# Third attention of a four-layer block: steps of eight heads instead of four, loop unrolled

## The chip, the cores and the metric

One core of a Trainium2 chip (trn2) runs the whole program in one launch. The metric is the device time in microseconds (us) of one execution. The kernel before took 1252.55 us, the median of three runs (1248.08 to 1259.8). The engines are TensorE (PE; its weight loads are listed as PEld), VectorE (DVE), ScalarE (ACT), GpSimd (POOL) and SyncE (SP). Each takes its instructions in order; they meet through semaphores.

## What is computed

Four layers, each an attention-like mixer and a feed-forward part, over x of 4 batches x 256 tokens x 256 features. Everything that is changed is in the mixer of the third layer (names l2_...). Cut to what matters, it is:

```python
# 4 batches, 256 queries, 256 keys, 32 heads of 8 features, 64 context rows
q, k, v = heads(h @ Wq), heads(h @ Wk), heads(h @ Wv)      # h: normalised x
q, k = q * cos + rotate_half(q) * sin, k * cos + rotate_half(k) * sin
scores = einsum('bhqd,bhkd->bhqk', q, k) / sqrt(8) + mask
out = einsum('bhqk,bhkd->bhqd', softmax(scores), v)
a_k, a_v = heads(context @ Wk), heads(context @ Wv)
a = tanh(gate) * softmax(einsum('bhqd,bhkd->bhqk', q, a_k) / sqrt(8))
out = out + einsum('bhqk,bhkd->bhqd', a, a_v)
x = x + tanh(g) * (out.reshape(...) @ Wo)
```

All of it is in float32.

## The kernel before

The third attention runs batch by batch, each batch in two halves of 128 queries (j = 0, 1). The features of q stand on the partitions, 16 heads on each of C = 2 chunks of 128. A product can't take eight partitions of one head alone, so GpSimd writes key blocks (`l2_kdiag`) in which the keys are multiplied by a 0/1 pattern of the head's partitions; one product then gives the scores of several heads side by side.

The work is cut into *units*. A self unit is four heads x 256 keys = 1024 columns, two PSUM banks (`l2_sc[u % 2]`, so two units fit); a context unit is sixteen heads x 64 context rows. A half batch has 8 self units and 2 context units (`TU` = 10), a batch 20 (`BU`). For each unit, in this order:

- TensorE, `scores(u)` (L1742): two products of 512 columns, for self units on two groups of 64 partitions.
- VectorE, `shift(u)`: for self units four instructions of 256 columns that add the mask, write the result to `l2_prob` and keep the row's maximum (L1941), then one small sign change of the maxima (L1946); for context units a maximum (L1949) and a subtraction (L1950) of 1024 columns.
- ScalarE, `exps(u)`: four exponentials with row sums (L1861), or one of 1024 columns (L1865).
- TensorE, `turn_probs(u)`: eight 128x128 transposes, four into PSUM bank 5 (L1750) and four into bank 6 (L1754).
- ScalarE copies bank 5 out (L1871), VectorE bank 6 (L1957), into `l2_probT`; for context units ScalarE copies both.
- TensorE, `weigh(u)` (L1770; context L1775): eight products of 32 columns of spread values (`l2_vwide`), each onto one of four sets of 32 output partitions of bank 7.

A float32 product is two records (load and multiply) in the trace; a transpose is one.

`scores(u + 2)` stands ahead of the transposes of unit u. Four probability buffers (`LAG`) lie between. A context unit's sums over 64 columns are made by GpSimd in a tree of additions (`context_sums`, L1667, last step L1669). Then VectorE takes reciprocals (`inverse_sums`, L1964 to L1969), TensorE transposes them (`turn_sums`, L1784), VectorE scales the products (`scale_products`, L1974, L1976), TensorE multiplies by Wo (`result`, L1790) and VectorE adds to x (`add_result`, L1981).

Between the units of a batch the next one is prepared: `normalise` (L177 to L193, with a power on GpSimd, L199), four projections `project` (L1716), each followed by a multiplication on VectorE (`multiply`, L1924) out of the same PSUM bank 0, then at the end of the batch `project_values` (L1723) and ScalarE's `values_out` (L1847, L1850). GpSimd's `prepare` adds the rotated parts (L1633) and writes the key blocks (L1646, L1653). Keys, queries, mask and values have one buffer each, so the batch's last turn of sums and result come before the next batch's steps. The first three batches are a hardware loop, the last is written out; in the last, VectorE also rounds the next stage's weights (`f2_weights_vector`, L2150 to L2154) between units.

## Time and profile before

| what | us |
|---|---|
| median of three runs | 1252.55 |
| the profiled execution | 1253.42 |
| its span, first to last instruction | 1251.5 |
| TensorE busy | 899.1 |
| VectorE busy | 679.1 |
| ScalarE busy | 382.3 |
| GpSimd busy | 322.8 |

The busy times are of the whole program, over stages with different limits; the granted clock of TensorE over all of it was 0.821 of full speed. A wait is given with the engine and line that ended it. "Idle before" in brackets is the time that the engine stood still just before an instruction. PE durations of neighbouring records overlap, so an interval from start to start is the safer reading.

### The profile page before, as it was taken

To read this page: it belongs to the slowest core of one execution; us is meant where nothing else is said; L and a number is where in the kernel's file an instruction comes from. 1 tells how busy PE (TensorE), PEld (TensorE's weight loads), DVE (VectorE), ACT (ScalarE), POOL (GpSimd) and SP (SyncE) were. 2 spreads that over 40 slices of the span, in tenths; PEclk is the share of its full clock that TensorE was granted. 3 is DMA by queue.
4 is the path that set the end of the run, shared out by engine and by line. 5 is a ranking of instruction groups with operands and counts; after the bars stand their busy time and mean duration, and the time that the engine had idled before them with its cause. 6 is when DMAs were issued, how large, how long until landed. Compare 5 with 4: busy or idle time off the path is not lost.

```text
span 1251.5 us, 16413 instructions
## 1 busy us (share of the span) xinstructions
PE 899.1 (72%) x5314; PEld 615.3 (49%) x5314; DVE 679.1 (54%) x1762; ACT 382.3 (31%) x931; POOL 322.8 (26%) x375
## 2 busy tenths in 40 slices
PE   5888788869688865877269979799888644236661
PEld 3455454546576654775246546455445322125551
DVE  1454188732366654534346857668696787662222
ACT  1222122213011111221046766657566333111110
POOL 2100000000121110540542424405422122126773
PEclk8887699969788895898599989989899556557886
DMA  5000500000000004596400000000000910113446
GB/s 204 1 0 0 149 11 0 0 10 1 1 1 0 0 10 150 185 297 196 158 1 2 10 0 0 8 0 2 7 1 2 389 61 1 68 37 67 77 76 134
DMA packets 30562, 72.48 MB, mean 58 GB/s; under 512 B 6792, under 2 KB 17737, under 8 KB 28878
## 3 DMA queue, kind: packets, MB, share of 16 engines
q1 hardware_dynamic: 22062, 56.61, 12.9%
q0 software_dynamic: 8448, 15.21, 6.3%
q8 instruction: 28, 0.46, 0.2%
q14 instruction: 24, 0.20, 0.1%
HBM read 57.63 MB, written 14.17 MB: 57 GB/s over the span
## 4 chain that ended last, share of the span: by engine, by line
issue 34%; PE 26%; DVE 17%; POOL 13%; DMA 5%; ACT 3%; SPq 1%; POOLq 0%; DVEq 0%; ACTq 0%
PE psum L1245 3%; PE psum L1742 3%; POOL scratch L1667 3%; POOL attn_region L1646 2%; PE psum L1716 2%; DMA ffn_region<-in_f_experts_dram 2%; PE psum L880 1%; DVE attn_region L1941 1%; POOL scratch L2628 1%; POOL l_sums L2636 1%; POOL scratch L822 1%; POOL scratch L1354 1%; PE psum L1770 1%; POOL attn_region L1653 1%; PE psum L1254 1%
## 5 line engine op out<-in xcount | busy, mean ns | idle before, releaser
L1861 ACT ACTIVATE attn_region<-attn_region 128x256 f32<-128x256 f32 x256 | 126.8, 497 | 39.7 <-DVE attn_region L1946 38.7
L1941 DVE CUSTOM_DVE_ANT_0 attn_region<-psum,attn_region 128x256 f32<-128x256 f32 x256 | 93.2, 420 | 32.7 <-PE psum L1742 31.0
L1742 PE MATMUL psum<-attn_region 64*128 64x512 f32 (+1 forms) x320 | 106.9, 659 | 2.6 <-POOL attn_region L1646 1.6
L199 POOL TENSOR_TENSOR ln_rstd<-ln_mv,minus_half 128x2 f32<-128x2 f32 x20 | 13.9, 697 | 344.3 <-DVE ln_mv L183 334.2
L1295 DVE SCALAR_TENSOR_TENSOR scratch<-scratch,psum 128x256 f32<-128x256 f32 x36 | 15.2, 421 | 131.9 <-ACT scratch L1282 131.9
L1750 PEld LDWEIGHTS psum<-ident,attn_region 128*128 128x128 f32 x320 | 35.1, 142 | 61.5 <-issue 44.6
L1871 ACT ACTIVATE scratch<-psum 128x512 f32<-128x512 f32 x80 | 46.6, 583 | 47.7 <-PE psum L1750 47.7
L574 PE MATMUL psum<-ffn_region,xT 128*128 128x512 f32 x128 | 60.5, 620 | 0.7 <-ACT xT L214 0.7
L1754 PE MATMUL psum<-ident,attn_region 128*128 128x128 f32 x320 | 49.2, 277 | 13.2 <-DVE scratch L1957 13.0
L2636 POOL DMA_INDIRECT l_sums<-ffn_region,scratch x32 | 50.6, 1582 | 28.0 <-DVE ffn_region L2761 21.1
L1667 POOL TENSOR_TENSOR scratch<-attn_region 128x512 f32<-128x512 f32 x16 | 20.4, 1277 | 131.5 <-ACT attn_region L1865 131.0
L1750 PE MATMUL psum<-ident,attn_region 128*128 128x128 f32 x320 | 51.9, 285 | 2.8 <-ACT scratch L1871 2.0
L1224 PE MATMUL psum<-ident,scratch 128*128 128x128 f32 x128 | 23.7, 317 | 41.6 <-issue 36.7
L1861 ACT ACTIVATION_READ_ACCUMULATOR attn_region<-attn_region 128x1 f32 x256 | 48.0, 188 | 0.0
L1742 PEld LDWEIGHTS psum<-attn_region 64*128 64x128 f32 (+1 forms) x320 | 31.7, 193 | 29.4 <-issue 28.0
L1275 ACT ACTIVATE scratch<-psum 128x512 f32<-128x512 f32 x32 | 19.1, 597 | 87.3 <-PE psum L1224 87.3
L1770 PE MATMUL psum<-scratch,attn_region 128*32 128x128 f32 x1024 | 42.0, 283 | 5.1 <-ACT scratch L1880 5.1
L1342 POOL DMA_INDIRECT scratch<-l_rows,scratch x32 | 30.5, 954 | 56.9 <-DVE scratch L1497 31.7
L1754 PEld LDWEIGHTS psum<-ident,attn_region 128*128 128x128 f32 x320 | 37.2, 142 | 16.3 <-DVE scratch L1957 16.3
L822 POOL TENSOR_TENSOR scratch<-scratch 128x256 f32<-128x256 f32 x32 | 23.0, 724 | 82.4 <-DVE scratch L1059 82.4
L1957 DVE COPY scratch<-psum 128x512 f32<-128x512 f32 x64 | 44.0, 688 | 0.3
L1245 PE MATMUL psum<-scratch,ffn_region 128*128 128x128 f32 x256 | 34.3, 291 | 11.5 <-issue 11.5
(386 smaller groups left out, 2077.5 us busy)
## 6 DMA issues: line engine op xcount, KB each, us to landing
ffn_region<-in_f_experts_dram SPq DMA_DIRECT2D x33, 384.0 KB, 5.1
attn_region<-in_f_experts_dram SPq DMA_DIRECT2D x4, 3072.0 KB, 20.1
l_expert_rows<-prob SPq DMA_DIRECT2D x16, 256.0 KB, 4.6
ffn_region<-in_f_w_dram SPq DMA_DIRECT2D x1, 2048.0 KB, 11.9
attn_region<-in_l_wo_dram SPq DMA_DIRECT2D x1, 2048.0 KB, 15.1
l_rows<-scratch SPq DMA_DIRECT2D x2, 1024.0 KB, 5.0
attn_region<-in_l_w_dram SPq DMA_DIRECT2D x1, 1536.0 KB, 6.9
ffn_region<-in_f_gate_dram SPq DMA_DIRECT2D x1, 1408.0 KB, 5.8
```

The lines of the kernel that those rows point to most:

```text
L574: ins = pe.matmul(ps[:, n * BANK:(n + 1) * BANK], xT[:, c, j * P:(j + 1) * P], f0_w[:, w, c, n * BANK:(n + 1) * BANK], start=(c == 0), sto ...
L1245: ins = pe.matmul(gu3_ps[i % 2][:, k, a, :], weights(i, k)[:, at:at + P], xgT[:, i % 2, k, c, :], start=(c == 0), stop=(c == C - 1))
L1667: st.done(pool.tensor_tensor(half, part[:, :, 0:width], part[:, :, width:2 * width], ALU.add))
L1742: ins = pe.matmul(l2_sc[u % 2][:, n * BANK:(n + 1) * BANK], l2_qT[rows, c, j * P:(j + 1) * P], keys, start=True, stop=True)
L1750: ins = pe.transpose(l2_pt_ps[0][:, g * P:(g + 1) * P], l2_prob[:, u % LAG, g * P:(g + 1) * P], ident[:, :])
L1754: ins = pe.transpose(l2_pt_ps[1][:, g * P:(g + 1) * P], l2_prob[:, u % LAG, (HALF + g) * P:(HALF + g + 1) * P], ident[:, :])
L1770: ins = pe.matmul(l2_o_ps[rows, 0, c, :], l2_vwide[:, at:at + W], l2_probT[:, u % 2, 2 * g + e, :], start=(h == 0 and e == 0), stop=(h == ...
L1861: ins = act.activation(l2_prob[:, u % LAG, g * S:(g + 1) * S], l2_prob[:, u % LAG, g * S:(g + 1) * S], ACT.Exp, bias=l2_neg[:, u % LAG, g: ...
L1871: act.activation(l2_probT[:, u % 2, 0:HALF, :].rearrange("p g q -> p (g q)"), l2_pt_ps[0], ACT.Copy).then_inc(s_pt, 1)
L1941: st.mark(dve.tensor_tensor_reduce(out=l2_prob[:, u % LAG, g * S:(g + 1) * S], in0=l2_sc[u % 2][:, g * S:(g + 1) * S], in1=l2_mask[:, j, : ...
L1957: dve.tensor_copy(l2_probT[:, u % 2, HALF:, :].rearrange("p g q -> p (g q)"), l2_pt_ps[1]).then_inc(s_pt_b, 1)
L2636: pool.indirect_dma_start(sums3[e % 2][:, :], bass.IndirectOffsetOnAxis(ap=slot_row[:, e:e + 1], axis=0), y3[:, e % YSLOTS, :], None, comp ...
```

## The change

Self units become steps of eight heads (2048 columns, all four score banks, one buffer), context steps of all 32 heads; a half batch has 4 + 1 steps, a batch 10. Scores are products on four groups of 32 partitions, one bank each. Each group of four transposes is copied out and followed, two groups later, by its weighing products. Copies alternate between ScalarE (bank 5) and VectorE (bank 6); `l2_probT` has four buffers. Each shift and exponential is done in two halves (r = 0, 1). Probabilities have two buffers of 2048 columns instead of four of 1024. Queries, mask and spread values get a second buffer, and values are projected in step 5 of the batch before. The loop over batches is written out, so the end of batch b (`turn_sums(b, 1)`, `result(b, 1)` and their partners) stands in steps 0 to 2 of batch b + 1. The projections of the next batch stand two in a step, in steps 3 and 4. The rounding of the next stage's weights is spread over the batches.

```diff
+        NQ = P // (HQ * HD2)
         W = HQ * HD2
-        SELF = C * HQ
-        CROSS = C
-        TU = SELF + CROSS
+        SELF, TU = C * 2, C * 2 + 1
         BU = TB * TU
-        LAG = 4
...
-        l2_kdiag = attn_region.take([P, C, HQ, 2, S])
+        l2_kdiag = attn_region.take([P, C, HQ, S])
...
+        l2_mask = attn_region.take([P, 2, TB, S])
+        l2_qT = attn_region.take([P, 2, C, S])
...
-        l2_prob = attn_region.take([P, LAG, 1024])
-        l2_probT = scratch.take([P, 2, 8, P])
+        l2_prob = attn_region.take([P, 2, NQ, BANK])
+        l2_probT = scratch.take([P, NQ, BANK // P, P])
...
-        l2_sc = [bank(1, 2), bank(3, 2)]
+        l2_sc = [bank(1 + g) for g in range(NQ)]
...
+            for b in range(B):
+                if b + 1 < B:
+                    ln_gpsimd(pool, b + 1 + 4 * B)
+                    clamp_mask(b + 1)
+                context_sums(b, 0)
+                if b + 1 < B:
+                    prepare(b + 1)
+                context_sums(b, 1)
...
+            def scores(u):
+                b, j, k = u // BU, u % BU // TU, u % TU
+                if u:
+                    pe.wait_ge(s_shift, SHIFT0 + 2 * u)
...
+                for g in range(NQ):
+                    rows = slice(W * g, W * g + W)
+                    if k < SELF:
+                        c, half = k // 2, k % 2
+                        ins = pe.matmul(l2_sc[g], l2_qT[rows, b % 2, c, j * P:(j + 1) * P],
+                                        l2_kdiag[rows, c, 2 * half:2 * half + 2, :].rearrange("p a k -> p (a k)"), start=True, stop=True)
+                    else:
+                        for c in range(C):
+                            ins = pe.matmul(l2_sc[g][:, c * HQ * SK:(c + 1) * HQ * SK], l2_qT[rows, b % 2, c, j * P:(j + 1) * P],
+                                            l2_akdiag[rows, c, :, :].rearrange("p h k -> p (h k)"), start=True, stop=True)
+                ins.then_inc(s_score, 1)
...
+            def turn_sums(b, j):
+                pe.wait_ge(s_rep, TB * b + j + 1)
...
+            for u in range(B * BU):
+                b, v = u // BU, u % BU
+                if u + 1 < B * BU:
+                    scores(u + 1)
+                for g in range(NQ):
+                    turn_probs(u, g)
+                    weigh(NQ * u + g - 2)
+                if b and v == 0:
+                    turn_sums(b - 1, 1)
+                if b and v == 1:
+                    result(b - 1, 1)
+                if b + 1 < B:
+                    if v == 2:
+                        turn(b + 1)
+                    if v in (3, 4):
+                        project(b + 1, 2 * (v - 3))
+                        project(b + 1, 2 * (v - 3) + 1)
+                    if v == 5:
+                        project_values(b + 1)
+                if v == 6:
+                    turn_sums(b, 0)
+                if v == 7:
+                    result(b, 0)
...
+            for u in range(B * BU):
+                b, v = u // BU, u % BU
+                evac(NQ * u)
...
+                if u + 1 < B * BU:
+                    exps(u + 1, 0)
+                evac(NQ * u + 2)
+                if u + 1 < B * BU:
+                    exps(u + 1, 1)
...
+            def shift(u, r):
...
+                if r == 0:
+                    dve.wait_ge(s_score, SCORE0 + u + 1)
+                    if u >= 2:
+                        dve.wait_ge(s_ptT, TURN0 + 2 * u - 2)
+                        dve.wait_ge(s_ptT_b, 2 * u - 2)
+                    if u >= 2 and (u - 2) % TU == SELF:
+                        dve.wait_ge(s_csum, 2 * ((u - 2) // TU + 1))
...
+            weight_steps = {(0, 8): 0, (0, 9): 1, (1, 6): 2, (1, 8): 3, (2, 6): 4, (2, 8): 5, (3, 1): 6}
...
+            for u in range(B * BU):
+                b, v = u // BU, u % BU
+                if u + 1 < B * BU:
+                    shift(u + 1, 0)
+                evac(NQ * u + 1)
+                if u + 1 < B * BU:
+                    shift(u + 1, 1)
+                evac(NQ * u + 3)
+                if b:
+                    if v == 0:
+                        inverse_sums(b - 1, 1)
+                    if v == 1:
+                        scale_products(b - 1, 1)
+                    if v == 2:
+                        add_result(b - 1, 1)
+                if b + 1 < B:
+                    if v == 1:
+                        normalise(b + 1)
+                    if v in (3, 4):
+                        multiply(b + 1, 2 * (v - 3))
+                        multiply(b + 1, 2 * (v - 3) + 1)
...
```

## Rows read from the trace of the kernel before

**Rows 1.** Table of stretches: us, busy us and instructions per engine, clock, DMA.

```profile
642.50:971.50 329.00, 284.81 (x2438) 169.47 (x2438) 235.88 (x778) 206.37 (x644) 113.13 (x148) 0.95 0.01 3
```

**Rows 2.** Order of time, TensorE, one self unit: start, us, engine, line, operation.

```profile
701.65 1.13 PE L1742 MATMUL psum<-attn_region 64*128 64x512 f32 x4
702.71 0.66 PE L1750 MATMUL psum<-ident,attn_region 128*128 128x128 f32 x4
703.20 0.60 PE L1754 MATMUL psum<-ident,attn_region 128*128 128x128 f32 x4
703.73 0.65 PE L1770 MATMUL psum<-scratch,attn_region 128*32 128x128 f32 x16
704.30 1.13 PE L1742 MATMUL psum<-attn_region 64*128 64x512 f32 x4
```

**Rows 3.** Order of time, TensorE, stretches of 0.04 and 0.03 us: records already running.

```profile
703.53 0.27 PE L1754 MATMUL psum<-ident,attn_region 128*128 128x128 f32 x1
703.73 0.32 PE L1770 MATMUL psum<-scratch,attn_region 128*32 128x128 f32 x4
...
704.30 0.70 PE L1742 MATMUL psum<-attn_region 64*128 64x512 f32 x2
```

**Rows 4.** Order of time, VectorE: that self unit and a context unit.

```profile
703.01 0.42 DVE L1941 CUSTOM_DVE_ANT_0 attn_region<-psum,attn_region 128x256 f32<-128x256 f32 x1 [0.35 <-PE psum L1742]
...
704.51 0.17 DVE L1946 TENSOR_SCALAR attn_region<-attn_region 128x4 f32<-128x4 f32 x1
704.60 0.69 DVE L1957 COPY scratch<-psum 128x512 f32<-128x512 f32 x1
...
708.98 1.22 DVE L1949 TENSOR_REDUCE attn_region<-psum 128x16 f32<-128x1024 f32 x1 [1.04 <-PE psum L1742]
710.24 1.22 DVE L1950 TENSOR_TENSOR attn_region<-psum,attn_region 128x1024 f32<-128x1024 f32 x1
```

**Rows 5.** Order of time, ScalarE: first exponential of a unit and its copy.

```profile
702.09 0.51 ACT L1861 ACTIVATE attn_region<-attn_region 128x256 f32<-128x256 f32 x1 [1.19 <-DVE attn_region L1946]
...
704.07 0.57 ACT L1871 ACTIVATE scratch<-psum 128x512 f32<-128x512 f32 x1
```

**Rows 6.** Groups by line, 642 to 972 us: busy us, mean ns, idle before.

```profile
L1742 PEld LDWEIGHTS psum<-attn_region 64*128 64x128 f32 (+1 forms) x320 | 31.7, 193 | 29.4 <-issue 28.0 <-POOL attn_region L1633 0.7 <-DVE attn_region L1946 0.3
...
L1946 DVE TENSOR_SCALAR attn_region<-attn_region 128x4 f32<-128x4 f32 x64 | 19.2, 299 | 2.2
```

**Rows 7.** Order of time, TensorE, GpSimd and VectorE: end of a batch.

```profile
803.11 1.99 PE L1723 MATMUL psum<-attn_region,xT 128*128 128x256 f32 x8
...
804.45 0.21 POOL L1669 TENSOR_TENSOR attn_region<-scratch 128x16 f32<-128x16 f32 x1
...
808.13 0.21 POOL L1669 TENSOR_TENSOR attn_region<-scratch 128x16 f32<-128x16 f32 x1
808.38 0.35 DVE L1964 RECIPROCAL attn_region<-attn_region 128x32 f32<-128x32 f32 x1 [6.04 <-POOL attn_region L1669]
...
809.83 1.11 PE L1784 MATMUL psum<-ident,scratch 128*128 128x128 f32 x4 [4.73 <-DVE scratch L1969]
...
811.70 0.42 DVE L1976 TENSOR_TENSOR scratch<-scratch 128x256 f32<-128x256 f32 x1
...
814.18 2.08 PE L1742 MATMUL psum<-attn_region 64*128 64x512 f32 x4
```

**Rows 8.** Order of time, VectorE and TensorE: normalisation, a projection, weight rounding.

```profile
735.99 0.74 DVE L177 BATCH_NORM_STATS2 ln_stats<-x 128x6 f32 x2
...
738.91 0.42 DVE L1941 CUSTOM_DVE_ANT_0 attn_region<-psum,attn_region 128x256 f32<-128x256 f32 x1
...
748.39 1.99 PE L1716 MATMUL psum<-xT,attn_region 128*128 128x256 f32 x8
...
750.43 0.69 DVE L1924 SCALAR_TENSOR_TENSOR scratch<-psum,attn_region 128x512 f32<-128x512 f32 x1 [1.04 <-PE psum L1716]
...
907.94 1.68 DVE L2150 TENSOR_SCALAR ffn_region<-ffn_region,scratch 128x2816 f32<-128x2816 f32 x1
```

## What the change does to the time: a prediction

> **What bounds the kernel now.** The table of stretches puts the third attention at 642.5 to 971.5 us, 329.0 us of the span, TensorE busy for 284.8 of it at a granted clock of 0.95, with almost no transfers [rows 1]. So it is an instruction pipeline, and I read next what one unit (four heads, 128 queries) costs each engine. TensorE's order of time shows a unit from one score to the next without a gap: scores 701.65, first four transposes 702.71, second four 703.20, weighing 703.73, next scores 704.30 [rows 2]. That is 1.06 + 0.49 + 0.53 + 0.57 = 2.65 us. VectorE spends 1.67 us on a unit's four mask-and-maximum instructions and the sign change (703.01 to 704.68) and 0.69 on its copy [rows 4]; ScalarE 1.98 on four exponentials and 0.57 on its copy [rows 5]. TensorE is the bound by a little: 2.65 against about 2.4 and 2.55. The second thing to see is the end of a batch: after the projection of the next values at 803.11 TensorE has next to nothing until the next batch's score at 814.18 [rows 7]. VectorE stands idle 6.04 us for GpSimd's context sums, then inverse sums, their transposes, scaling and result follow one after another. That drain is 11.07 - 1.99 = 9.1 us in each batch; the last one ends the stage.
>
> **How far TensorE's tiles overlap.** Of two score products on two 64-row groups both are running 0.02 us after the first began, and four weighing records are running within 0.04 us on four sets of output partitions [rows 3]. So the "four different sets" of the title exist already; what is new is that a group of four follows each copy, and that scores use four 32-row groups.
>
> **The plain step after (eight heads).**
> *Scores.* Four products, one for each row group, where two units used four on two groups. I let all four run together, as two row groups and four column sets do: 1.06 us for eight heads. The bounds are 1.06 and 2.12 (two after two).
> *Transposes and weighing.* The same 16 transposes and 32 weighing records, now alternating 4 and 8. A lone transpose is 0.27 and four are 0.60, so 0.11 apart [rows 2, 3]; four are 0.44, and the 0.57 of sixteen weighing records is four rounds of 0.11 plus 0.13. A group of 4 + 8 is 0.44 + 0.22 + about 0.28 of changes = 0.94, four of them 3.76. TensorE's step is 4.82 against 5.30: it saves 0.48.
> *But the scores have lost their second buffer.* Two units had two banks each; a step fills all four, and scores(u+1) waits for both shifts of step u, while shift(u+1) waits for those scores. VectorE's round: shift 1.59 to the start of the copy (703.01 to 704.60), copy 0.69, shift 1.67, about 0.05 to TensorE, then 703.01 - 701.65 = 1.36 until the scores can be read [rows 2, 4]: 5.36. The second copy (0.69) fits into the 1.36. TensorE ends its step 0.5 us before the second shift does, and ScalarE needs 2 x (1.98 + 0.57) = 5.1; neither is late. So the hand-over sets the step, not TensorE.
> *Contention.* The sign change L1946 takes 0.17 in the unit read and 0.299 on average [rows 4, 6]; it ends both shifts, and lay hidden behind TensorE. Now it is bare: 2 x 0.13. Step: 5.36 + 0.26 = 5.62 us, against 5.30. **The steady state loses 0.3 a step.**
>
> **The context step.** VectorE: two halves of 1.26 + 1.22 = 2.48 [rows 4]. Its scores are two products of 256 columns, two records each, in each of four row groups. Together: four passes of 0.53 - 0.21 = 0.32 us, 1.3; one group after another: 16 x 0.21 = 3.4. No row decides; the code goes group by group, but rows 3 show the second group starting before the first has begun its second record, so I take 1.9, nearer the lower end. Step: 1.9 + 0.3 + 2.4 + 0.69 + 2.48 + 0.05 = 7.8, against two units of about 3.4.
> 31 steps x 5.62 + 8 x 7.8 = 236.6 us; the fortieth is in the tail.
>
> **What rides on the steps, beyond their length** (times from a step's scores on; a plain step's last copy ends at 6.2, its successor's scores can be read at 7.0).
> (a) Projections, now two in a step: the second waits for VectorE's multiplication of the first, which stands behind that step's last copy. Product to its reader 2.04, multiplication 0.69 [rows 8]. In the context step the copy ends at 8.4, the multiplication at 9.1, the second product at 11.0: +3.2. In the next, first product read at 6.9, multiplied at 7.6, second issued by 9.5: +3.9. Values, from 4.8 to 6.8: +1.2; the input's transposes +0.2. 8.5, three times: 25.5.
> (b) The old drain is spread over the next batch. GpSimd's sums are 3.68 each [rows 7]; the two begin when the first context exponential is done (some 1.1 us of the 1.98 of four), 5.8 us into that step, and end at 13.2. Their buffer is wanted at 7.8 + 5.6 + 1.4 = 14.8: no wait, with 1.6 to spare. The inverse sums (808.38 to 809.83, 1.45) run in step 0 after the last copy, and TensorE's transposes of them, 0.58, stand ahead of the next scores: 8.2, +2.6. In step 1 scaling (1.2) and normalisation (735.99 to 738.91, 2.92 [rows 8]) follow the last copy: 10.3 against 7.0, +3.3. That is 5.9 for batches 1 and 2; 5.4 for the last, where the result and not a normalisation ends it; 2.1 in batch 0, its normalisation alone: 19.3.
> (c) First halves of the queries: scaling and result 0.45 in each batch, 0.6 for the last inverse: 2.4.
> (d) The weight steps of the next stage, the longest 1.68 [rows 8], leave the last batch for the others: behind a scaling they cost nearly their length (1.6 and 1.0), elsewhere 0.9, 0.85 and 0.2: 4.5.
> Sum: 51.7.
>
> **Ends.** First score to second, with two shifts: 4.7. Tail after the last context step: the sums end at 5.4, inverse 1.5, transposes 0.7, scaling 1.2, result 1.2, add 0.5: 10.5. The doubled memset, unrolled loops and the second mask load I cost at nothing: the first two meet a wait for the context projection and a first pass through the old loop that ran at the same 2.65; SP issues two masks at once, the others wait for shifts two batches back, and GpSimd's clamp is done steps before its reader. Uncovered, a clamp would cost at least the 0.69 that VectorE takes for 512 columns [rows 8], each batch.
>
> **Sum.** 4.7 + 236.6 + 51.7 + 10.5 = 303.5 us for the 329.0, a gain of 25.5. From the profiled execution's 1253.4 (span 1251.5; the median shown is 1252.55, 0.9 less) that makes 1227.9, so **1228 us**. What is gained is the drain at the batch ends, not the step.
>
> **A rule weighed.** Sixteen weighing records carry 0.13 us beyond their rounds [rows 2, 3], a change of tile shape. The Trainium skill (TensorEngine Tiling (Array Packing), Key Properties) says that a change of tiling mode drains TensorE, which speaks against nine changes in a step where there were six; the rows agree in kind, and the sum stays what it is, for 3 x 0.1 us lie in the 4.82, which has 0.5 us of cover.
>
> **Rivals.** (1) *The four row groups run two after two.* Plain scores take 2.12, context ones 3.4, bare in the hand-over: 32 x 1.06 + 8 x 1.5 = 46, **1274 us**, slower. It decides from 25.5 / 40 = 0.64 us a step. For it: no row has four row groups at once. Against: two row groups overlap, and four column sets.
> (2) *The drain comes back inside the steps.* If GpSimd's sums are later than the 1.6 us to spare (they queue behind the next batch's key blocks), shift(u+1) waits for the probability buffer, with VectorE's copies behind it and TensorE's turns behind those: some 2.5 us for each of 8 halves, 20 us, **1248 us**.
> (3) *Four groups overlap only in part.* A weight load is 0.193 us [rows 6]; if the second pair loads after the first, each of two passes grows by that: 40 x 0.38 = 15, **1243 us**. For it: no row shows four loads on row groups; against it the two in rows 3. The Trainium skill (TensorE: Matmul & The Clock Gate, Part 3) measured a speed-up of 3.07 for four 32-row tiles, not 4; by it scores would be 4 x 1.06 / 3.07 = 1.38, an estimate near this rival; no row of before shows it.
> (4) *The hand-over is hidden* and ScalarE's 5.14 sets the step: 31 x 0.48 = 15, **1213 us**. Against it stands the wait in the code; for it, that GpSimd's key blocks halve and L1946 may meet it less.
>
> **How the numbers follow.** Forecast 0.52, its own range 1219 to 1240 (L1946 undisturbed gains 8, context scores at 1.3 gain 5, at 3.4 cost 12). Rivals: (1) 0.14, (2) 0.14, (3) 0.12, (4) 0.08. Faster by over 1% (about what a measurement of this kernel can tell from no change) is below 1240: the forecast and (4), 0.60. Slower is (1) and a little of (2): 0.15. Within 1%: the rest, 0.25. The range leaves out (1) and half of (4): 1213 to 1256.
>
> **What would show it.** Right: 5.4 to 5.8 us from score to score in plain steps, VectorE idle before its mask instructions until the scores in every step, TensorE short gaps before the scores; four score records started within 0.1 us; no hole of 9 us at batch ends; the stage near 303 us. Wrong: plain scores 2 us long (1); VectorE's mask instructions or inverse sums released by GpSimd (2); steps near 5.1 released by ScalarE (4). A clock in the stage below 0.95 would make every TensorE term wrong.

## The result, and the profile after

| | before | after |
|---|---|---|
| median of the runs, us | 1253.41 (20 runs, 1241.65 to 1266.09) | 1234.06 (20 runs, 1223.26 to 1248.77) |
| ratio, 95% interval | | 0.9846 (0.9815 to 0.9876) |
| profiled execution, us (span) | 1253.4 (1251.5) | 1233.35 (1231.1) |
| third attention, us | 329.0 [rows 1] | 309.8 |

The change made the kernel 1.5% faster; 1228 us had been forecast. The ratios, here and below, leave out runs more than 1.5% above the fastest of the same kernel (5 of the 20 after); medians and ranges are of all runs. Of the 20.4 us of span, 19.2 lie in the stage. Its row in the table of stretches of after answers to [rows 1]: us, then busy us and instructions of TensorE, its weight loads, VectorE, ScalarE and GpSimd, clock, DMA.

```profile
643.20:953.00 309.80, 259.70 (x2502) 148.71 (x2502) 236.40 (x794) 197.43 (x631) 88.05 (x131) 0.93 0.01 3
```

TensorE is busy for 25 us less than before and VectorE, at 236.4, for the same time as before. In the stage TensorE is now idle for 50.1 us, where it was for 44.2, so part of its saving turned into waiting; VectorE is idle for 73.4, where it was for 93.1.

**The plain step.** TensorE's order of time in after, one step of eight heads from score to score (start, us, engine, line, operation), to be held against [rows 2]:

```profile
773.31 1.14 PE L1726 MATMUL psum<-attn_region 32*128 32x512 f32 x8
774.38 0.66 PE L1743 MATMUL psum<-ident,attn_region 128*128 128x128 f32 x4
774.97 0.42 PE L1764 MATMUL psum<-scratch,attn_region 128*32 128x128 f32 x8
775.33 0.66 PE L1743 MATMUL psum<-ident,attn_region 128*128 128x128 f32 x4
...
778.15 0.66 PE L1779 MATMUL psum<-ident,scratch 128*128 128x128 f32 x4
778.74 1.14 PE L1726 MATMUL psum<-attn_region 32*128 32x512 f32 x8
```

Four products on four 32-row groups are over 1.07 us after they began (773.31 to 774.38), as long as two took on 64-row groups. Within the stretch from 773.30 to 773.34 four of their records are already running:

```profile
773.31 0.71 PE L1726 MATMUL psum<-attn_region 32*128 32x512 f32 x4
```

Transposes and weighing follow 0.95 apart (0.94 forecast). This step has a rider, that is work beyond a plain step's own: the 0.59 us of L1779. Without it TensorE's part is 4.84, against the forecast 4.82. VectorE in the same step:

```profile
774.70 0.42 DVE L1927 CUSTOM_DVE_ANT_0 attn_region<-psum,attn_region 128x256 f32<-128x256 f32 x1 [1.16 <-PE psum L1726]
...
776.20 0.17 DVE L1932 TENSOR_SCALAR attn_region<-attn_region 128x4 f32<-128x4 f32 x1
...
778.38 0.17 DVE L1932 TENSOR_SCALAR attn_region<-attn_region 128x4 f32<-128x4 f32 x1
```

It waits for the scores before its first mask instruction, and ends its second sign change (778.38 + 0.17) 0.2 us before the next scores start; here the rider fills that time on TensorE. A step without a rider shows the hand-over bare, for TensorE's next scores wait for VectorE's sign change:

```profile
654.51 1.14 PE L1726 MATMUL psum<-attn_region 32*128 32x512 f32 x8 [0.39 <-DVE attn_region L1932]
...
659.81 1.14 PE L1726 MATMUL psum<-attn_region 32*128 32x512 f32 x8 [0.39 <-DVE attn_region L1932]
```

Steps without a rider take 5.29 or 5.30 us, no more than two units did before. Context scores, 16 records, fill 1.10 us:

```profile
788.65 1.17 PE L1730 MATMUL psum<-attn_region 32*128 32x256 f32 x16
789.75 0.66 PE L1743 MATMUL psum<-ident,attn_region 128*128 128x128 f32 x4
```

**The batch end.** GpSimd in after, the end of the same batch as [rows 7]:

```profile
793.57 1.26 POOL L1655 TENSOR_TENSOR scratch<-attn_region 128x512 f32<-128x512 f32 x1 [2.42 <-ACT attn_region L1856]
...
802.00 0.21 POOL L1658 TENSOR_TENSOR attn_region<-scratch 128x16 f32<-128x16 f32 x1
```

and VectorE where it comes to the sums:

```profile
807.26 0.69 DVE L1945 COPY scratch<-psum 128x512 f32<-128x512 f32 x1
807.86 0.34 DVE L1952 RECIPROCAL attn_region<-attn_region 128x32 f32<-128x32 f32 x1
```

The sums are there at 802.21, VectorE at 807.86 without a wait. In [rows 7] it stood 6.04 us. Over the whole stage the waits of VectorE for these sums (us in total, times, longest) are, in before and in after:

```profile
DVE attn_region L1964 <- POOL attn_region L1669: 21.3, 4, 6.0
```

```profile
DVE attn_region L1952 <- POOL attn_region L1658: 1.7, 1, 1.7
```

19.6 us of waiting are gone, about the 19.2 by which the stage is shorter. That the two agree needs the rest to cancel, and it does: VectorE's other waits add up to some 72 us in both, though those for projections rose from 10.1 to 18.2 us and those for the result fell from 9.1 to 4.7. The experiments ask whether the wait for the sums is the cause.

**Where the forecast was missed.** Batches are counted from 0. TensorE in batch 1, the first two steps after the batch end:

```profile
728.03 1.11 PE L1779 MATMUL psum<-ident,scratch 128*128 128x128 f32 x4 [2.33 <-DVE scratch L1958]
729.07 2.09 PE L1726 MATMUL psum<-attn_region 32*128 32x512 f32 x8
...
737.85 1.13 PE L1785 MATMUL psum<-attn_region,scratch 128*128 128x256 f32 x4 [1.77 <-DVE scratch L1965]
738.91 1.14 PE L1726 MATMUL psum<-attn_region 32*128 32x512 f32 x8
```

TensorE waits 2.33 us for the inverse sums, the next scores then run 2.02 us (729.07 to 731.09) instead of 1.07, and 1.77 us more go to waiting in the next step. The steps of batches 1 and 2, in us; a step is counted as in the code, where it begins with the scores of the step after it, and lasts to the next scores. The forecast is that of the plain and context step with riders (a) and (b), without (c) and (d):

| step | 0 | 1 | 2 | 3 (context) | 4 | 5 | 6 | 7 | 8 (context) | 9 |
|---|---|---|---|---|---|---|---|---|---|---|
| forecast | 8.2 | 8.9 | 5.8 | 11.0 | 9.5 | 6.8 | 5.6 | 5.6 | 7.8 | 5.6 |
| batch 1 | 9.1 | 9.8 | 7.4 | 10.2 | 9.7 | 7.1 | 5.4 | 9.9 | 6.8 | 6.7 |
| batch 2 | 8.2 | 9.0 | 8.1 | 10.2 | 9.8 | 7.1 | 5.4 | 8.4 | 7.7 | 6.0 |

### The profile page after: what moved, and what is told of

The parts are those of the page before. It is cut to its first block, busy times and chain, and to the rows that moved or that the text cites. A ratio compares the mean times of both kernels' runs of the same rounds, so it can differ in the third digit from the quotient of the medians.

```text
span 1231.1 us, 15890 instructions
## 1 busy us (share of the span) xinstructions
PE 877.0 (71%) x5375; PEld 596.8 (48%) x5378; DVE 679.9 (55%) x1778; ACT 372.7 (30%) x915; POOL 300.0 (24%) x359
## 4 chain that ended last, share of the span: by engine, by line
PE 32%; issue 31%; DVE 20%; POOL 7%; DMA 5%; ACT 3%; SPq 1%; DVEq 0%; POOLq 0%; ACTq 0%
PE psum L1245 4%; DVE attn_region L1927 3%; PE psum L1702 3%; PE psum L1743 3%; PE psum L1726 2%; PE psum L1254 2%; DMA ffn_region<-in_f_experts_dram 1%; PE psum L880 1%; PE psum L1764 1%; POOL scratch L1354 1%; POOL scratch L822 1%; POOL scratch L1655 1%; PE psum L1224 1%; DVE attn_region L1937 1%; DMA scratch<-l_rows,scratch 1%
## 5 line engine op out<-in xcount | busy, mean ns | idle before, releaser
L1743 PE MATMUL psum<-ident,attn_region 128*128 128x128 f32 x640 | 109.3, 296 | 13.0 <-DVE scratch L1945 12.5
L1927 DVE CUSTOM_DVE_ANT_0 attn_region<-psum,attn_region 128x256 f32<-128x256 f32 x256 | 92.9, 418 | 31.6 <-PE psum L1726 30.5
L1295 DVE SCALAR_TENSOR_TENSOR scratch<-scratch,psum 128x256 f32<-128x256 f32 x36 | 15.2, 421 | 131.0 <-ACT scratch L1282 131.0
L1764 PE MATMUL psum<-scratch,attn_region 128*32 128x128 f32 x1024 | 56.0, 291 | 1.5 <-ACT scratch L1869 1.5
L2631 POOL DMA_INDIRECT l_sums<-ffn_region,scratch x32 | 50.6, 1582 | 26.4 <-DVE ffn_region L2756 19.6
L1945 DVE COPY scratch<-psum 128x512 f32<-128x512 f32 x80 | 55.0, 687 | 3.6 <-PE psum L1743 3.6
L1726 PE MATMUL psum<-attn_region 32*128 32x512 f32 x256 | 42.8, 742 | 11.7 <-DVE attn_region L1932 6.0
L1342 POOL DMA_INDIRECT scratch<-l_rows,scratch x32 | 30.5, 954 | 55.3 <-DVE scratch L1497 31.5
L2623 POOL DMA_INDIRECT scratch<-l_rows,scratch x32 | 31.5, 984 | 41.3 <-DVE scratch L2748 31.8
L1702 PE MATMUL psum<-xT,attn_region 128*128 128x256 f32 x128 | 35.5, 425 | 8.0 <-DVE scratch L1908 7.3
L1245 PE MATMUL psum<-scratch,attn_region 128*128 128x128 f32 x256 | 41.2, 329 | 0.0
## 6 DMA issues: line engine op xcount, KB each, us to landing
attn_region<-in_f_experts_dram SPq DMA_DIRECT2D x4, 3072.0 KB, 20.4
```

What stands on the lines that cost most here:

```text
L1245: ins = pe.matmul(gu3_ps[i % 2][:, k, a, :], weights(i, k)[:, at:at + P], xgT[:, i % 2, k, c, :], start=(c == 0), stop=(c == C - 1))
L1702: ins = pe.matmul(bank(0)[:, m * S:(m + 1) * S], l2_w[:, a, c, m * P:(m + 1) * P], xT[:, c, :], start=(c == 0), stop=(c == C - 1))
L1726: ins = pe.matmul(l2_sc[g], l2_qT[rows, b % 2, c, j * P:(j + 1) * P], l2_kdiag[rows, c, 2 * half:2 * half + 2, :].rearrange("p a k -> p (a ...
L1743: ins = pe.transpose(l2_pt_ps[n % 2][:, t * P:(t + 1) * P], l2_prob[:, u % 2, t, g * P:(g + 1) * P], ident[:, :])
L1764: ins = pe.matmul(l2_o_ps[rows, 0, c, :], l2_vwide[:, b % 2, at:at + W], turned, start=(h == 0 and e == 0), stop=(h == HQ - 1 and e == 1))
L1927: st.mark(dve.tensor_tensor_reduce(out=l2_prob[:, u % 2, g, r * S:(r + 1) * S], in0=l2_sc[g][:, r * S:(r + 1) * S], in1=l2_mask[:, b % 2, ...
```

## The experiments

Each ratio is to the kernel before, on the same chip in the same hours; before had medians of 1255.3, 1254.4, 1257.4 and 1255.5 us in the four groups of runs. Where medians of different groups are compared the before beside them moved by up to 3 us, and differences below about 4 us are not read.

**1. Is it the spreading of the drain?** The drain of the second half put back to the batch ends, all else as after:

```diff
-                if b and v == 0:
-                    turn_sums(b - 1, 1)
-                if b and v == 1:
-                    result(b - 1, 1)
+                if b + 1 < B and v == BU - 1:
+                    weigh(NQ * u + 2)
+                    weigh(NQ * u + 3)
+                    turn_sums(b, 1)
+                    result(b, 1)
```

> The end of each batch (inverse sums, their transposes, scaling, result, adding to x, for the second half of the queries) is put back behind the last step of its own batch; all else is as in the changed kernel. Theory D: the overlap of the batch end with the next batch is the gain. Then a hole of about 9 us on TensorE comes back at three batch ends, less the 5.9 us by which steps 0 and 1 were lengthened: about 10 us slower than the changed kernel, ratio to the kernel before 0.992 or more. Rival D2: what the drain of before lost was mainly the wait for the context sums, and these now end before the last step does; then some 5 to 6 us of chain come back at each batch end and 6.5 us of growth of steps 0 to 2 go: between 5 us faster and 2 us slower than the changed kernel, ratio 0.980 to 0.987.

Measured: 1231.62 us, ratio 0.9823 (0.9764 to 0.9882), no slower than after. GpSimd's last instruction of the sums and VectorE's order of time at the end of batch 1 (after the same step as above):

```profile
794.47 0.21 POOL L1658 TENSOR_TENSOR attn_region<-scratch 128x16 f32<-128x16 f32 x1
```

```profile
794.43 0.69 DVE L1947 COPY scratch<-psum 128x512 f32<-128x512 f32 x1
795.04 0.34 DVE L1954 RECIPROCAL attn_region<-attn_region 128x32 f32<-128x32 f32 x1
```

No wait stands in VectorE's second row; GpSimd's sums had ended at 794.68. The step with the drain lasts 12.60 us and the two after it 6.09 and 5.29, together 24.0; the same three intervals take 23.8 in after (6.66, 8.17 and 8.97, from 795.45 on). So what was spread came back at the same price: the spread drain is worth nothing here. Put back, the chain of the drain makes its step 7.3 us longer than a plain one; what the batch ends of before had beyond such a chain is the wait for the sums.

**2. Is the hand-over the plain step's bound?** Each score bank is handed over by itself, in both directions:

```diff
+                    if after_self:
+                        pe.wait_ge(s_bank_read, NQ * (u - 1 - (u - 1) // TU) + g + 1)
...
+                    if k < SELF and g + 1 < NQ:
+                        ins.then_inc(s_bank_full, 1)
```

> The hand-over of the score banks is done bank by bank: a product into a bank waits only for the mask instruction that read this bank last, and the next mask instruction only for its own bank. Theory H (hand-over of scores sets the plain step): VectorE's round falls to 1.6 + 0.7 + 1.7 + 0.7 = 4.7, ScalarE's 5.14 becomes the bound, plain steps go from 5.3 to 5.4 to about 5.15, VectorE's idle time before its mask instructions shrinks from 30 us to under 10; 4 to 8 us faster than the changed kernel. Rival T (TensorE sets the step): no change of the plain step, within 2 us of the changed kernel.

Measured: 1226.23 us, ratio 0.9750 (0.9691 to 0.9809). TensorE's order of time, score to score:

```profile
658.65 1.14 PE L1731 MATMUL psum<-attn_region 32*128 32x512 f32 x8
...
663.50 1.14 PE L1731 MATMUL psum<-attn_region 32*128 32x512 f32 x8
```

4.85 us, where after takes 5.30: TensorE's own 4.84 is what remains. The hand-over set the plain step, as forecast; the next bound is TensorE, not ScalarE as expected, and VectorE's waits before its mask instructions fell from 30.5 to 21.2 us, not to under 10. The kernel gains far less than 31 times 0.45, for hardly a step has no rider: only two show the whole of it. In the profiled executions the stage, from first to last scores, takes 279.6 us against 291.3. Of these 11.7 us, 5.3 lie between the first scores of batch 2 and those of batch 3 (75.1 against 80.4), in steps that also met the full clock where after had the low one; that part is not shown to be the hand-over's.

**3. TensorE filled.** The first group of each step's transposes is done twice, 0.44 us more of TensorE in each of 40 steps:

```diff
-                for t in range(BANK // P):
+                for t in list(range(BANK // P)) * (2 if g == 0 else 1):
```

> Four transposes more in each of the 40 steps (the first group of each step is done twice, onto the same place): 0.44 us of TensorE work a step. Theory H: a plain step has about 0.5 us in which TensorE waits for VectorE, so plain steps stay within 0.1 us of 5.3 to 5.4, and the whole is 0 to 6 us slower than the changed kernel. Rival T: 40 x 0.44 = 17 to 18 us slower.

Measured: 1233.64 us, ratio 0.9833 (0.9780 to 0.9887): 17.6 us of added work cost nothing in sum. The steps tell more. A plain step goes from 5.30 to 5.47, so 0.27 of the 0.44 fits into the hand-over; the steps after a projection go from 7.06 to 7.49 and from 5.43 to 5.87, so there TensorE is the bound. Something gave that back; one thing seen is the clock: scores that run 1.8 us or longer stand in nine of the 40 steps of after and in three here.

**4. The wait of step 0 filled.** Twenty transposes stand in TensorE's wait for the inverse sums, ahead of step 1:

```diff
+                if j and b + 1 < B:
+                    pe.wait_ge(s_res, 4 * NT + TB * b + j + 1)
+                    for _ in range(20):
+                        pe.transpose(l2_repT_ps[:, 0:P], ident[:, :], ident[:, :])
```

> Twenty more transposes (2.2 us of TensorE) at each of three batch ends, in the wait of TensorE for the inverse sums in step 0, into a bank that is free then. Theory C: what lengthens step 1 over the forecast is the clock that fell in that wait (scores take 2.02 us instead of 1.07); with the wait filled the clock is granted in full afterwards, scores of step 1 take 1.07 in the three batches, and step 1 is 1 us or more shorter: 3 to 5 us faster than the changed kernel in spite of more work. Rival: the clock does not matter there, since other engines are waited for: step 1 within 0.3 us, the whole the same.

Measured: 1228.23 us, ratio 0.9770 (0.9710 to 0.9831), which overlaps that of after. The scores of step 1 now take 1.07 us in all three batches, as expected. Step 1 is 8.00 us in batch 1 where after has 9.84, but 8.94 against 8.97 in batch 2, where TensorE then waits 2.02 us for the scaled products, and four scores still run 1.8 us or longer. What the low clock costs by itself is left open by this run.

**5. Is it GpSimd's order?** In the kernel before, next batch's rotated queries, mask clamp and context key blocks stand ahead of the second half's sums, 794.61 to 801.04 us in the trace. Turned round, nothing else changed:

```diff
+                if not first:
+                    context_sums(b - 1, 1)
                 pool.wait_ge(s_score, b * BU + (U0 + 1))
                 if not first:
                     rotated(b, 0, l2_qT)
                     clamp_mask(b)
```

> The kernel before, with one thing changed: on GpSimd the context sums of a batch's second half stand ahead of the next batch's rotated queries, mask clamp and context key blocks, not behind them. No step of eight, no row groups, no second buffer, the drain stays at the batch ends. In the trace of before those three operations run from 794.61 to 801.04 us and the sums after them end at 808.13-808.34, which VectorE awaits for 6.04 us. Theory S (what the change gained is that GpSimd's sums no longer stand behind work that waits for the last scores of a batch; that came with the second buffers, and the spreading of the drain added nothing): the sums end about 802.4, VectorE is free at 802.1, so 5.7 us for each of three batches: 17 us faster than before, 1233 to 1239, nearly all that the whole change brought. Rival (the gain comes from the steps of eight heads and the spread drain, and the sums are only what VectorE happens to wait for last): the wait reappears at the rotated queries or at the clamp, at most 1.5 us a batch, 1248 to 1254.

Measured: 1262.58 us, ratio 1.0051 (1.0008 to 1.0093): it is a little slower, outside both forecasts. TensorE's order of time at the end of batch 1:

```profile
803.30 2.08 PE L1745 MATMUL psum<-attn_region 64*128 64x512 f32 x4 [7.53 <-POOL attn_region L1633]
```

The next batch's first scores are issued ahead of the drain and need the rotated queries. With the sums first, those are late: the wait changed its place to the rotated queries, as the rival had it, but at a higher price. I had counted the queries as wanted only after the drain.

**6 to 8. What the spreading could have given.** First, the spread batch end one step later (the first half's likewise):

```diff
-                if b and v == 0:
-                    turn_sums(b - 1, 1)
                 if b and v == 1:
+                    turn_sums(b - 1, 1)
+                if b and v == 2:
                     result(b - 1, 1)
                 if b + 1 < B:
-                    if v == 2:
+                    if v == 3:
                         turn(b + 1)
```

> The kernel after, with the spread end of a batch one step later: transposes of the inverse sums in step 1 of the next batch, its result in step 2, normalisation in 2, the input's transposes in 3, projections in 4 and 5, values in 6; the first half's likewise one step later, and two weight steps with them. The work is the same. In the trace of after TensorE waits 2.33 us in step 0 and 1.77 in step 1 of such a batch, its next scores run at the low clock (2.02 for 1.07 us), and the input's transposes wait for a residual addition that VectorE does only at the end of step 2. Theory W (these waits cost the time, since TensorE stands in its program order at work that VectorE has not reached): steps 0 to 3 of batches 1 to 3, 31.8 us in batch 1, lose 3 to 5 us a batch: 1219 to 1226. Rival V (the hand-over between VectorE and TensorE sets every step, so VectorE's added work of 6.1 us a batch lengthens the steps wherever it stands): 1229 to 1235, no more than 1 to 2 us a batch gained.

Measured: 1218.61 us, ratio 0.9739 (0.9682 to 0.9797), theory W's figure. TensorE's waits for the inverse sums and for the scaled products over the stage, in after, and what is left of them in this run (us in total, times, longest):

```profile
PE psum L1779 <- DVE scratch L1958: 8.7, 4, 2.6
...
PE psum L1785 <- DVE scratch L1965: 7.2, 4, 2.0
```

```profile
PE psum L1779 <- DVE scratch L1958: 2.8, 1, 2.8
```

13.1 us of them are gone; those for VectorE's copies rose by 4.3 (12.5 to 16.8), and TensorE's work took 252.3 us for 259.7, at a granted clock of 0.95 for 0.93. The waits, with the low clock behind them, were the cost, not VectorE's added work. In addition, the weight steps between the two multiplications of a projection step:

```diff
                         multiply(b + 1, 2 * (v - 4))
+                        f2_weights_vector(dve, st, 1 + 2 * b + v - 4, bank(0))
                         multiply(b + 1, 2 * (v - 4) + 1)
```

> As the kernel with the batch end one step later, and six of the seven weight steps of the next stage (0.85 to 2.46 us each on VectorE) stand between the two multiplications of each projection step, where VectorE waits about 2.0 us for the second projection anyway. If that wait is real cover, the 4.5 us that the prediction charged for these steps go, and the 2.51 us that one of them cost TensorE in batch 1 too: 4 to 6 us below the kernel with the batch end later alone. Rival: the longer ones (1.7 to 2.5 us) push the second multiplication out, and the projections grow by as much: within 2 us of it.

Measured: 1211.94 us, ratio 0.9681 (0.9625 to 0.9737), 6.7 below the last. The intervals overlap, but the steps agree: the two projection steps take 10.46 and 9.83, 10.61 and 9.83, 12.24 and 9.83 us in batches 0 to 2, with the weight steps in them, and 10.46 and 9.83, 12.19 and 9.83, 12.26 and 9.83 in the last run, without. None is longer, so the wait is real cover. TensorE's order of time in batch 1, the instructions that waited 2.33 and 1.77 us in after:

```profile
727.39 0.66 PE L1779 MATMUL psum<-ident,scratch 128*128 128x128 f32 x4
727.98 1.14 PE L1726 MATMUL psum<-attn_region 32*128 32x512 f32 x8
...
732.82 1.13 PE L1785 MATMUL psum<-attn_region,scratch 128*128 128x256 f32 x4
```

Neither waits, and the scores between run at full speed. Steps 0 to 2 of that batch last 5.29, 5.87 and 5.90 us. Third, the hand-over of run 2 as well:

> The last, and scores handed over bank by bank as in the run of that name: the next step's four score products each start when VectorE has done with their own bank, and VectorE's mask instructions start when the first bank is written. There it was worth 7 us against after. If the three act on different waits the gains add: 7 us below the kernel with batch end later and weight steps covered, 1208 to 1214. If the hand-over is already partly hidden there, 2 to 4 us below it.

Measured: 1209.66 us, ratio 0.9627 (0.9574 to 0.9681). That is the fastest kernel here, some 25 us below after. Its lead over the last is 2.3 us by the medians and some 7 by the ratios, whose intervals overlap, and the profiled executions are equal (1208.48 and 1208.40): whether the gain of run 2 added is left open.

**9 and 10. Are the second buffers the gain?** GpSimd's old order in the new kernel, rotated queries and clamp behind the last scores and ahead of the sums, once with the drain at the batch ends and once spread:

```diff
-                rotated(b, 0, l2_qT[:, b % 2, :, :])
+                if b == 0:
+                    rotated(b, 0, l2_qT[:, b % 2, :, :])
                 rotated(b, 1, l2_kT)
...
                     pool.wait_ge(s_score, SCORE0 + BU * b)
+                    rotated(b, 0, l2_qT[:, b % 2, :, :])
+                    clamp_mask(b)
```

> The kernel with the drain put back to the batch ends, and on GpSimd the order that the kernel before had: the next batch's rotated queries and mask clamp wait for the last scores of the batch and stand, with the context key blocks, ahead of the second half's context sums, as if there were no second buffers. The run that only turned this order round in the kernel before made nothing faster, for there the wait went to the next scores, which need the rotated queries: with single buffers one of the two is late. Theory B (the second buffers are the gain, since with them both are early; at the batch ends VectorE does not wait for the sums any more, where before it waited 6.04 us): now the sums begin some 1 us after the scores of the last step, and 1.27 + 1.49 + 1.2 us further back, 5 to 7 us later than in the run with the drain put back, and VectorE stands idle for that in each of three batches: 15 to 20 us slower than that run, 1246 to 1252, the time of before. Rival (the gain lies in the steps of eight heads or in the halved GpSimd work): at most 2 us a batch, 1232 to 1238.

Measured: 1233.38 us, ratio 0.9811 (0.9763 to 0.9859): the rival's figure, the theory fell. GpSimd's order of time at the end of batch 1, the context scores having started at 793.75, and VectorE where it comes to the sums:

```profile
795.16 1.27 POOL L1623 TENSOR_TENSOR attn_region<-scratch 128x512 f32<-128x512 f32 x1 [8.93 <-PE psum L1732]
796.40 1.49 POOL L1618 TENSOR_SCALAR attn_region<-attn_region 128x512 f32<-128x512 f32 x1
797.86 1.18 POOL L1643 TENSOR_TENSOR attn_region<-attn_region 128x256 f32<-128x256 f32 x2
799.00 1.25 POOL L1658 TENSOR_TENSOR scratch<-attn_region 128x512 f32<-128x512 f32 x1
...
807.62 0.22 POOL L1661 TENSOR_TENSOR attn_region<-scratch 128x16 f32<-128x16 f32 x1
```

```profile
808.17 0.34 DVE L1956 RECIPROCAL attn_region<-attn_region 128x32 f32<-128x32 f32 x1
```

The late work starts 1.4 us after the context scores began, since the context scores of all 32 heads are done in one step; in before it started 5.4 us after (789.18 to 794.61). And the key blocks take 1.18 us where they took 3.77. So the sums begin 5.25 us after the scores, hardly later than in after (4.92), where they wait for the exponentials anyway. They end at 807.84; VectorE comes at 808.17, without a wait.

> The kernel after, its batch end spread over the next batch as it is, and the same late order on GpSimd. If the spreading is a second remedy for the same wait (theory B), it has room that is unused in after: the sums end at 802.2 us in batch 2 there and VectorE comes to the inverse sums at about 807; 5 to 7 us later they are late by 1 to 3 us a batch, 1237 to 1243, some 10 us faster than the run with the end drain and late sums. If the spreading hides nothing, 1246 to 1252, as with the end drain. If late sums cost nothing here, 1231 to 1236.

Measured: 1230.45 us, ratio 0.9744 (0.9674 to 0.9813); the sums end 5.6 us before VectorE wants them, and late sums cost nothing here either.

**11. After once more**, beside those two:

> The kernel after once more, on the same chip and beside the same runs of the kernel before as the two with late sums, so that differences of some microseconds can be read: 1228 to 1240.

Measured: 1237.80 us, ratio 0.9846 (0.9786 to 0.9907).

**12. The wait given back.** The kernel of run 9, with the sums meant to be about 5 us later still:

```diff
+                    for rep in range(4 if b else 0):
+                        st.done(pool.tensor_tensor(l2_akdiag[:, c, :, :],
+                                                   l2_akT[:, c:c + 1, b * SK:(b + 1) * SK].to_broadcast([P, HQ, SK]),
+                                                   four_of.unsqueeze(2).to_broadcast([P, HQ, SK]), ALU.mult))
```

> The kernel with the drain at the batch ends and late sums once more, with GpSimd writing the context key blocks four times more (the same values, eight instructions of 0.59 us, about 5 us with their waits) ahead of the second half's sums, in three batches. Late sums alone cost nothing there, for all context scores of a batch are now done 4.0 us earlier after the first of them than in the kernel before (1.4 against 5.4 us), and the key blocks are 1.2 us where they were 3.8: the sums ended at 807.84 us in batch 2, VectorE came to them at 808.17. Theory T (what the change gained is the 6.04 us in which VectorE waited for the sums at each of three batch ends, and this goes as soon as GpSimd is some 6 us earlier, by whichever of these means): now the sums end some 5 us after VectorE is there, TensorE's next scores with them, 14 to 16 us in all: 1246 to 1250. Rival (the gain lies in TensorE's or VectorE's steps; the sums are not what sets the batch end): 1231 to 1238.

Measured: 1248.63 us, ratio 0.9970 (0.9934 to 1.0006). The drain at the batch ends costs nothing by itself (run 1); with GpSimd's sums made late as well, the new kernel is about as slow as the old. VectorE's order of time at the end of batch 1 (the expectation calls it batch 2), and its wait for the sums over the stage:

```profile
820.01 0.35 DVE L1960 RECIPROCAL attn_region<-attn_region 128x32 f32<-128x32 f32 x1 [5.56 <-POOL attn_region L1665]
```

```profile
DVE attn_region L1960 <- POOL attn_region L1665: 16.3, 4, 5.6
```

16.3 - 1.7 = 14.6 us of wait came back (run 9 has the 1.7 of after), and the time rose by 1248.6 - 1233.4 = 15.2 by the medians, by some 20 by the ratios. The three steps with a drain take 17.20, 18.52 and 17.89 us, where run 9 has 11.72, 13.12 and 12.40: 5.4 or 5.5 more in each.

## Why the prediction was right, and where it was not

The side and the time were right (1228 against 1234), the sum less so than it looks: the stage is 309.8 us against 303.5, out of errors of both signs. The steps themselves, at 5.30 and 6.79 us, are 18 us shorter in sum than forecast; what rides on them took, with the ends as forecast, some 76 us (309.8 - 31 x 5.30 - 8 x 6.79 - 15.2), where 51.7 had been added up. That the total came so near is luck to that extent.

- **Plain step: its bound right, contention too large.** 5.30 us without riders against 5.62. The hand-over of 5.36 stands, as run 2 shows; the 0.26 for the sign change was wrong, as its mean fell from 0.299 to 0.215 us. Over 31 steps 10 us too long. The sentence that the steady state loses 0.3 a step falls: it neither loses nor gains.
- **Context step: scores mis-sized.** 6.79 against 7.8; its 16 records took 1.10 us where 1.9 was taken between 1.3 and 3.4. Over 8 steps 8 us too long.
- **Four row groups: right.** 1.07 us, against 2.12 of rival (1). Rival (3) falls by the same row. The speed-up of 3.07 for four row tiles in the Trainium skill (TensorE: Matmul & The Clock Gate, Part 3), by which scores would have been an estimated 1.38, does not hold here: the measurement decides.
- **(a) Projections: lengths right** in steps 3 to 5 (10.2, 9.7 and 7.1 against 11.0, 9.5, 6.8), in part by the steps' being shorter: over bare steps the riders are 3.4, 4.4 and 1.8 against 3.2, 3.9 and 1.2. **The input's transposes were not 0.2.** Step 2 took 7.4 and 8.1 us against 5.8. Behind TensorE's transposes stands a wait for the residual addition of the old batch, which VectorE does only at the end of step 2 (745.19 to 745.66, transposes at 745.77). The prediction did not name that wait.
- **(b) The drain's pieces, priced too low, and the wrong thing called the gain.** Steps 0 and 1 are up to 0.9 us longer than forecast, with TensorE waiting in its own order and the clock lowered behind the wait. More important is the sentence that the drain at the batch ends is what is gained. The drain of [rows 7] had two parts: 6.04 us of VectorE's wait for GpSimd, and the chain behind it. Only the first was gained; the second costs the same at the end as spread (run 1). The prediction had the number that tells it: it has the sums end 13.2 us after the context scores (13.56 in after), and VectorE, after the context step (7.8) and a plain one up to its last copy (6.2), is there at 14.0. I never made that comparison for a drain left where it was.
- **(d) Weight steps: mis-sized.** 4.5 us were charged for all, of which 1.6 and 1.0 for those behind a scaling; step 7, which such a one delays in batches 1 and 2, is 4.3 and 2.7 longer than the plain step forecast. One took 2.46 us and delayed VectorE's shift and copy, for which TensorE waited 2.51. VectorE's and TensorE's orders of time in after:

```profile
780.12 2.46 DVE L2147 TENSOR_SCALAR ffn_region<-ffn_region 128x2816 f32<-128x2816 f32 x1
```

```profile
785.21 1.09 PE L1743 MATMUL psum<-ident,attn_region 128*128 128x128 f32 x4 [2.51 <-DVE scratch L1945]
```

- **The clock** was 0.93 in the stage, below the 0.95 that was named as making every TensorE term wrong. The terms read at full clock came out all the same (1.07 and 4.84); what the low clock took shows in nine scores of 1.8 us or longer, for which the sum has no term.
- **Rival (2)** falls, no mask instruction waited for GpSimd; of the inverse sums only the last batch's did, 1.7 us. **Rival (4)** falls in after and is half made true by run 2, which takes the hand-over away and finds TensorE, not ScalarE, next.

**The cause, as far as the runs settle it.** The gain is VectorE's wait for the context sums: it goes with the change (19.6 us), stays away when the drain is put back (run 1) or the second buffers' early order is taken away (run 9), and giving back 14.6 us of it costs 15 to 20 (run 12). The rest of the change made gains and losses that cancel; which of them would show alone was not run. What made the sums early is over-determined. In run 9 the longer steps suffice, by context scores that end in one step and smaller key blocks. Whether the second buffers would have sufficed without it was not run; run 5 shows that without either no order does.

## To carry to other kernels

Before a drain is spread, split it into the wait at its head and the chain behind it: the wait can go without moving anything, and the chain, once spread, costs as much as before if each piece is wanted in the very step that makes the piece ahead of it. Leave a whole step between the engine that makes a piece and the one that takes it; that step more was worth 13 to 15 us here, the spreading itself nothing. Long instructions with no reader near belong where their engine waits for a product anyway (some 7 us in run 7).

## What was not expected of the hardware

- Four products on four 32-row groups take no longer than two on 64-row groups (1.07 and 1.06 us), though each has its own weight load; 16 records of half the length take 1.10.
- VectorE and GpSimd hold each other up. The weight step of 2.46 us above ran while GpSimd wrote a key block from 779.99 to 781.10; in run 7 the same instruction takes 1.62, with no GpSimd work beside it: 0.84 less, for 0.98 us of overlap. The Trainium skill (SBUF — State Buffer, SBUF: two separate sides) states that the two share a port pair, which whoever starts first holds for its whole instruction; on VectorE's side this is for instructions in a mode with two ports, or with two inputs in SBUF. If the weight step is one of them, which no row tells, it would end at an estimated 781.10 + 1.62 = 782.72; it ended at 782.58, so the trace agrees within 0.14. In the other direction, GpSimd's four additions of a sum took 3.24 us beside a weight step of 1.75 and 1.99 without one.
- More TensorE work was free in sum (run 3): the mean granted clock over the span rose from 0.808 to 0.824 (0.815 to 0.825 in its six runs, 0.799 to 0.820 in the 20 of after), and long scores became fewer, three for nine. In after the granted clock was 1.00 from 723 to 726 us, while TensorE worked, and 0.50, the lower of its two levels, from 729.1 to 731.1, behind the wait of 2.33 us.
